# A routed expert layer on one core: TensorE's slot program as one loop, with weights addressed through registers

### What does this kernel compute?

```python
logits = jnp.einsum('bth,eh->bte', x, router_w) + router_b
topv, topi = jax.lax.top_k(logits, TOP_K)          # 2 of 8
gates = jax.nn.softmax(topv, axis=-1)
def body(acc, inputs):
    e, gw, uw, dw = inputs                         # gw, uw: 1024 x 256, dw: 256 x 1024
    w = jnp.sum(gates * (topi == e), axis=-1)
    h = jax.nn.silu(jnp.einsum('bth,fh->btf', x, gw)) * jnp.einsum('bth,fh->btf', x, uw)
    y = jnp.einsum('btf,hf->bth', h, dw)
    return (acc + y * w[..., None], None)
```

### Which lines change?

VectorE writes one more table into `ctl`: for each slot the number of its expert, at most E - 1. TensorE's nested loops become one loop over the slots 1 to total - 1. In each turn it loads the expert of this slot and of the slot before, takes the buffer as the expert's number modulo 4, and waits on `lo_split` in every slot. The weights in `gate_up` and `down` are cut out of `w_hi` and `w_lo` by that buffer's number, which is a register's value inside the loop and a constant outside of it.

```diff
-        ctl = sb("ctl", [P, NS + 1 + E + 1], I32)
-        ENDS, AHEAD = NS, NS + 1 + E
+        ctl = sb("ctl", [P, NS + 1 + E + 1 + NS], I32)
+        ENDS, AHEAD, OWNER = NS, NS + 1 + E, NS + 1 + E + 1
...
             link(v.tensor_reduce(expert, at_or_after, AX.X, ALU.add))
+            beside(v.tensor_scalar(ctl[:, OWNER:OWNER + NS], expert, float(E - 1), None, ALU.min))
...
+            hi_of, lo_of = (w[:, :].rearrange("p (b n) -> p b n", b=NBUF) for w in (w_hi, w_lo))
+
+            def weights(part, buf, at, width):
+
+                if isinstance(buf, int):
+                    return part[:, buf, at:at + width]
+                return part[:, ds(buf, 1), at:at + width].rearrange("p b n -> p (b n)")
...
-                        for part, x_parts in ((w_hi, (0, 1)), (w_lo, (0,))):
+                        for part, x_parts in ((hi_of, (0, 1)), (lo_of, (0,))):
                             for k in range(KC):
-                                col = buf * EW + at + k * F + (h * HF + f) * P
+                                col = at + k * F + (h * HF + f) * P
                                 for xp in x_parts:
-                                    last = mm(ps[:, f * P:(f + 1) * P], part[:, col:col + P], rows[:, xp * KC + k, :],
+                                    last = mm(ps[:, f * P:(f + 1) * P], weights(part, buf, col, P), rows[:, xp * KC + k, :],
...
-                    at = buf * EW + 2 * KC * F + f * D
-                    for i, (hid, w) in enumerate(((h_hi, w_hi), (h_hi, w_lo), (h_lo, w_hi))):
-                        last = mm(y, hid[:, f, :], w[:, at:at + D], start=(f + i == 0), stop=(f == FC - 1 and i == 2))
+                    at = 2 * KC * F + f * D
+                    for i, (hid, part) in enumerate(((h_hi, hi_of), (h_hi, lo_of), (h_lo, hi_of))):
+                        last = mm(y, hid[:, f, :], weights(part, buf, at, D), start=(f + i == 0), stop=(f == FC - 1 and i == 2))
...
-            def slot(s, buf, last_buf):
-
+            flip_rows(0)
+            keep_warm(3)
+            slot_gate_up(0, 0, 0, first=True)
+            flip_rows(1)
+            slot_gate_up(0, 1, 0, first=True)
+            total = load_total(pe)
+
+            with pe.Fori(1, total) as s:
+                expert = pe.value_load(ctl[0:1, ds(s + OWNER, 1)], min_val=0, max_val=E - 1)
+                before = pe.value_load(ctl[0:1, ds(s + (OWNER - 1), 1)], min_val=0, max_val=E - 1)
+                buf, last_buf = expert & (NBUF - 1), before & (NBUF - 1)
+                pe.wait_ge(lo_split, expert * NPC + NPC)
                 slot_gate_up(s, 0, buf)
                 slot_down(s - 1, 0, last_buf)
                 slot_gate_up(s, 1, buf)
                 flip_rows(s + 1)
                 slot_down(s - 1, 1, last_buf)
...
-            with pe.Fori(0, E // NBUF) as four:
-                before = load_last(four, -1, -1, NSLOT - 2)
-                last = load_last(four, 0, 0, NSLOT - 2)
-                for buf in range(NBUF):
-                    with pe.If(before + 1 < last):
-                        with pe.Fori(before + 2, last + 1) as s:
-                            slot(s, buf, buf)
-                    if buf + 1 < NBUF:
-                        following = load_last(four, buf + 1, 0, NSLOT - 2 if buf + 2 < NBUF else NSLOT - 1)
-                        next_expert(last + 1, four * NBUF + (buf + 1), buf + 1)
-                    else:
-                        with pe.If(four < E // NBUF - 1):
-                            next_expert(load_last(four, buf, 0, NSLOT - 2) + 1, four * NBUF + NBUF, 0)
-                    before, last = last, following
-            last = pe.value_load(ctl[0:1, ENDS + E:ENDS + E + 1], min_val=E - 1, max_val=NSLOT - 1)
             for h in range(2):
-                slot_down(last, h, (E - 1) % NBUF, ps_y_last)
+                slot_down(total - 1, h, (E - 1) % NBUF, ps_y_last)
```

### What did one profiled run look like?

One profiled execution on the slowest core, in us unless ns is written; L12 is line 12 of the kernel. 1 busy time (PEld: TensorE's weight loads), 2 busy tenths in 40 slices (PEclk: granted clock), 3 DMA queues, 4 the chain that ended last, 5 costly groups with the idle time before them and its releaser, 6 DMA issues.

```text
span 492.7 us, 15132 instructions
## 1 busy us (share of the span) xinstructions
PE 427.8 (87%) x5194; PEld 384.0 (78%) x5195; DVE 279.9 (57%) x582; ACT 216.3 (44%) x363; POOL 235.1 (48%) x275
## 2 busy tenths in 40 slices
PE   0678879898988989999999999964999997999980
PEld 0456657677744889999999999964999997999970
DVE  2788889897359265656565656543255555333320
ACT  5613556455650045454545454533255555233320
POOL 5758777767764676652343324333143244213121
PEclk9999989899998699999999999988899999999995
DMA  8995441100022536456523452342415412111120
GB/s 284 329 404 162 150 161 43 43 21 23 21 68 104 204 99 212 110 175 155 149 50 109 138 149 53 109 141 32 143 23 149 141 21 24 13 21 12 20 23 11
DMA packets 18239, 53.00 MB, mean 108 GB/s; under 512 B 2888, under 2 KB 11464, under 8 KB 16110
## 3 DMA queue, kind: packets, MB, share of 16 engines
q1 hardware_dynamic: 9532, 36.92, 21.5%
q0 software_dynamic: 8240, 14.03, 14.5%
q10 hardware_dynamic: 432, 1.57, 0.9%
HBM read 45.83 MB, written 8.91 MB: 111 GB/s over the span
## 4 chain that ended last, share of the span: by engine, by line
PE 57%; issue 4%; DVE 2%; ACT 1%; DMA 1%; ACTq 1%; POOL 0%; DVEq 0%; POOLq 0%
PE bank L1453 37%; PE bank L1463 16%; PE bank L1440 2%; DVE area_h L1201 1%; PE bank L1431 1%; PE bank L1243 1%; DMA out<-area_n,idx_end 1%; DVE area_h L1206 1%; PE bank L1426 1%; ACT w_hi L696 0%; POOL out L627 0%; ACT area_h L794 0%; ACTq L696 0%; ACT area_n L809 0%; ACTq L311 0%
## 5 line engine op out<-in xcount | busy, mean ns | idle before, releaser
L1453 PE MATMUL bank<-area_h,w_hi 128*128 128x128 f16 x2240 | 197.3, 223 | 15.7 <-issue 14.4
L1453 PEld LDWEIGHTS bank<-area_h,w_hi 128*128 128x128 f16 x2240 | 155.3, 100 | 18.7 <-issue 15.5
L1453 PE MATMUL bank<-area_h,w_lo 128*128 128x128 f16 x1120 | 156.8, 222 | 0.0
L1463 PE MATMUL bank<-w_hi,area_h 128*128 128x256 f16 x560 | 103.3, 273 | 0.5 <-DVE area_h L1206 0.5
L800 ACT ACTIVATE area_h<-area_h 128x512 f16<-128x512 f32 x70 | 44.1, 630 | 121.7 <-DVE area_h L1201 104.6
L1453 PEld LDWEIGHTS bank<-area_h,w_lo 128*128 128x128 f16 x1120 | 88.1, 100 | 0.0
L1018 DVE SCALAR_TENSOR_TENSOR w_lo<-staged,w_hi (+1 forms) x64 | 60.9, 988 | 44.0 <-ACT w_hi L696 44.0
L1463 PE MATMUL bank<-w_lo,area_h 128*128 128x256 f16 x280 | 76.4, 273 | 0.0
L614 POOL DMA_INDIRECT out<-area_n,idx_now x33 | 56.5, 1711 | 27.1 <-POOL area_n L608 27.1
L606 POOL COPY idx_now<-scatter_i 128x1 int32 (+1 forms) x33 | 10.2, 309 | 116.1 <-DMA out<-area_n,idx_now 116.1
L1201 DVE SCALAR_TENSOR_TENSOR area_h<-bank,area_h 128x512 f32<-128x512 f32 x70 | 48.0, 686 | 26.7 <-PE bank L1453 26.7
(11 more groups left out here) (197 smaller groups left out, 550.9 us busy)
## 6 DMA issues: line engine op xcount, KB each, us to landing
staged<-in_moe_w SPq DMA_DIRECT2D x16, 1536.0 KB, 7.3
c_rows<-w_lo SPq DMA_DIRECT2D x8, 256.0 KB, 2.2
area_h<-in_x SPq DMA_DIRECT2D x1, 1536.0 KB, 18.9
area_x<-in_x_cols SPq DMA_DIRECT2D x5, 256.0 KB, 2.6
w_lo<-in_int_w ACTq DMA_DIRECT2D x1, 768.0 KB, 7.0
w_hi<-in_mlp_w SPq DMA_DIRECT2D x1, 768.0 KB
area_x<-in_x_cols SPq DMA_DIRECT2D x1, 768.0 KB, 21.2
area_x<-c_rows,gather_i POOLq DMA_INDIRECT x40, 3.5
```

The lines of the kernel that those rows point to most:

```text
L1453: last = mm(ps[:, f * P:(f + 1) * P], part[:, col:col + P], rows[:, xp * KC + k, :], start=(i == 0), stop=(i == 3 * KC - 1))
L1463: last = mm(y, hid[:, f, :], w[:, at:at + D], start=(f + i == 0), stop=(f == FC - 1 and i == 2))
```

### What were the times without the change?

| | before |
|---|---|
| median of 3 runs | 494.09 us (492.73 to 494.88) |
| the profiled execution: its time | 494.44 us |
| the profiled execution: its span | 492.7 us |
| busy in the span: PE (matmul) | 427.8 us, 87% |
| busy: PEld (weight loads, overlap PE) | 384.0 us |
| busy: DVE | 279.9 us |
| busy: ACT | 216.3 us |
| mean granted TensorE clock | 0.958 |
| chain that ended last: PE gate/up and down lines | 37% and 16% of the span |
| idle of PE before the gate/up line, put down to issue | 14.4 us in 3 times |

### What was expected?

The prediction took TensorE's sequencer to become the slot stage's bound, 11.6 us a slot against the array's 8.2: 34 slots add 116 us, 17 go off, 494 + 99 = 593 us. It said 590 us, 8 times in 10 between 545 and 640.

### Faster or slower?

Change in run time: +29.8%.

The kernel after takes 641.32 us (641.11 to 642.87), before 494.26 us in the same comparison: 1.298 times as long, 95% interval 1.295 to 1.301. That is 147 us more, against 96 us in the prediction (590 us), and just outside of its range.

A forecast was written before the change was run, and what follows sets the result against it.

The forecast's parts named there:

- The price of an address: Slot stage: one FUSED_REGOPS per distinct address, about 0.12 us apart; 84 addresses make 10.1 us a slot.
- matmuls hide in it: TensorE's address steps: the 0.12 us pace is the sequencer's, not the array's, with one or two matmuls between.
- The term that was mis-sized: Each slot's two loads, waits and branch on TensorE's sequencer: 1.5 us, by estimate.
- the sum of the prediction: Whole kernel: 116 us come on over 34 slots, 17 go off; 494 + 99 = 593 us.
- The stops: TensorE's three issue stops, at an empty loop or jump back, vanish; with clock cost about 17 us come off.
- The strongest other way: Slot stage: 46 ns instructions overlap handing out matmuls, array stays the bound, 477 us; faster by over 0.5%: 0.07.
- The lower clock: After two of the stops, four matmuls take 0.61 instead of 0.39 us, costing about 3 us more.

### Why was the prediction right in kind and too small in size?

**Main cause, shown.** TensorE's sequencer has become the bound of the slot stage, through one register instruction for each distinct weight address: 80 of them in a slot, 9.8 of the 13.16 us that a slot takes, where the array needed 8.2 us before. With the same single loop and constant addresses (ones in place of the weights) the kernel took 503.1 us instead of 641.3; with the old nested loops and addresses in registers 610.7 us instead of 494.3. So addresses in registers cost 116 us in one structure and 138 us in the other. The 138 us are not all the address steps' own. By the terms of a slot, 10.3 us for all its addresses are 2.1 us more than the array's 8.2, about 71 us in 34 slots; and the loop's own 2.9 us, of which 9.05 - 8.2 = 0.85 us showed with constant addresses, comes on in full, about 70 us more. (These two are an estimate from the slot times; no run separates them.)

**The price of an address** was taken as 0.12 us from the flips of the kernel before, times 84 for the weights and the flip, 10.1 us a slot. This held: 10.3 us. So did the reading that matmuls hide in it: the gate and up addresses take 129 ns with two matmuls behind them (FUSED_REGOPS, 46 ns long) and 116 ns with one (ALU_OP, 32 ns long), and these two instructions differ in their own length by as much as in their distance. In down, where by the program's order one matmul follows a FUSED_REGOPS and two an ALU_OP, the distances are still 126 and 116 ns. With down's 16 addresses constant the time fell by 67 us, 2.0 us a slot.

The Trainium skill, "Advanced Engine Details and Errata", section "Sequencer Loop", has engine instructions pushed into a queue and control instructions executed by the sequencer itself, while other engine instructions can be read and queued. The trace agrees in that a second matmul behind a register instruction adds at most 3 ns to the distances above. But the register instructions themselves follow one another without a pause, and the loop's head, which hands out no matmul, leaves the array idle for 1.95 us in each slot.

**The term that was mis-sized** is the loop's own: two loads, the waits and the branch, estimated at 1.5 us a slot, are 2.9 us. The loads are only 0.3 us long each, but with the register instructions and the range assertion behind each, from the first load to the last instruction ahead of the first address, 1.8 us pass (in the last slot, 610.0 to 611.8); counter and branch take about 0.5 us, and the register arithmetic of the waits about 0.1 us for each instruction. 34 x 1.4 = 48 us is about what the sum of the prediction, 593 us, was short of (0.2 us a slot too little for the addresses and some 3 us too little for the stops pull in opposite ways). No row of a trace stood behind the 1.5 us, while the trace of the kernel before had most of the term, in a load of its loop bounds:

```profile
L1493 PEldq TENSOR_LOAD <-ctl x1: 311/311/311, 327.6 to 327.6; - x1
L1493 PEldq FUSED_REGOPS  x1: 151/151/151, 327.9 to 327.9; - x1
L1493 PEldq SEQ_ASSERT  x1: 18/18/18, 328.1 to 328.1; - x1
```

The next instruction starts at 328.22, so such a load fills 0.66 us, and a branch back to the start of a loop 0.27 us in most turns: 2 x 0.66 + 0.27 = 1.6 us ahead of any wait. With one load in place of two the kernel took 619.0 us, 0.65 us a slot less, so in a loop that the sequencer bounds this term counts in full. In the single loop with constant addresses only 0.70 us of it a slot showed at the array, 24 us in all, and with the stops gone that kernel was 9 us slower than the one before.

**The stops** of 4.27, 6.99 and 3.16 us went away as forecast, and were worth about 17 us or a little more: the three slots around them took 14.1, 16.9 and 13.2 us from flip to flip instead of 8.2, 19.6 us in all:

```profile
L1440 PEldq FUSED_REGOPS  x12: 46/46/51, 321.7 to 353.2; - x12
L1440 PEldq FUSED_REGOPS  x8: 46/46/51, 410.2 to 423.8; - x8
```

(Three flips and two, the last of each 0.4 us long: 31.1 us for two slots, 13.2 us for one.) The new sum is then 34 x (13.16 - 8.2) - 19.6 = 149 us, against 148.4 us between the two spans. Each of the three stops goes with a long branch of TensorE's sequencer:

```profile
L1506 PEldq COMPARE_BRANCH  x1: 4817/4817/4817, 322.5 to 322.5; - x1
L1502 PEldq COMPARE_BRANCH  x1: 3898/3898/3898, 336.7 to 336.7; - x1
L1506 PEldq COMPARE_BRANCH  x1: 3492/3492/3492, 411.0 to 411.0; - x1
```

The other branches of these two lines took 0.07 to 0.09 us. That code had to be brought in there is supported, not proven, by the instruction queue: 25 packets with 0.41 MB before, of which one each starts within these branches (at 325.0, 337.8 and 411.9 us; others start where nothing stopped), 7 with 0.11 MB after, none of them behind 186.7 us, and 29 with 0.48 MB and a stop of 8.6 us in the nested loops with registers. The Trainium skill, "Advanced Engine Details and Errata", section "ISA Cache", states an instruction cache of 128 KB for TensorE and cache lines of 16 KB. The packets here are of that size, 0.41 MB / 25.

**The strongest other way**, that the 46 ns instructions overlap with the handing out of matmuls and the array stays the bound (477 us), fell: a register instruction takes its 0.12 us of the sequencer although only 32 or 46 ns of it are shown as its duration.

### What carries over to other kernels?

Before a matmul's operands are addressed through a register inside a loop, count the distinct addresses of a turn, multiply by the distance of register instructions in the trace (0.12 us here, not their duration of 46 ns) and set that against the array's time for the same turn: 80 x 0.12 us against 8.2 us was lost from the start, while the four of a flip, with the sequencer 0.9 us ahead of the array, left no pause in the kernel before. Then add the turn's other register work, which counts in full once the sequencer is the bound. A loop's head of 2 to 3 us costs little where the array is the bound (0.70 us of pause a slot with constant addresses) and everything where the sequencer is. The shorter code did not pay for it here: the stops that it removed were worth 20 us.

### What did the runs show that was not expected?

The lower clock cost nothing. After the pause in each turn the granted clock fell to the 1.2 GHz level in many slots, and in others it did not. Two slots of the kernel after, one with it and one without (busy PE and the other engines, then the clock):

```profile
304.00:317.20 13.20, 11.25 (x127) 9.96 (x126) 4.84 (x7) 4.38 (x8) 2.14 (x3) 0.87 0.15 37
356.70:369.90 13.20, 11.12 (x128) 8.95 (x127) 4.84 (x7) 4.50 (x8) 2.14 (x3) 1.00 0.16 37
```

And the flips in the two halves of 300 to 400 us, of which the first has the lower clock in three slots and the second in one:

```profile
L1441 PEldq FUSED_REGOPS  x16: 46/46/46, 305.3 to 345.2; - x16
L1441 PEldq FUSED_REGOPS  x16: 46/46/46, 357.9 to 397.8; - x16
```

Both take 39.9 us for four flips, the last of them three slots behind the first: the slots have the same length to 0.1 us at either clock. The array, slowed to half, falls behind the sequencer and makes it up at full speed while the queue lasts: in the slot from 309.45 six matmuls took 0.62 us at the lower clock, and in the slot before, once the clock was back, 0.33 us until the queue was empty. That the sequencer's pace stays the same agrees with the Trainium skill, "Advanced Engine Details and Errata", section "Clock Domains": the sequencer of TensorE runs at 1.2 GHz whatever the array's clock. The mean clock of 0.928, below the 0.958 of before, is therefore no part of the 147 us. It goes with the pauses: with one load a slot, where none is longer than 1.3 us, the mean was 0.975.
